# Relu attention on eight cores: which engine moves which score item, the order of the products with v, and an inversion in three parts

## What was changed

The even items (the first of a round) are moved out by ScalarE and the odd ones by VectorE. The four matmuls with v of a round go head by head: item i for head 0, item i+1 for head 0, item i for head 1, item i+1 for head 1. Each head has its own semaphore to TensorE and back, so VectorE saves head 0 after head 0's last product alone, and the next group's products of a head wait for that head's save alone. The inversion is cut into its three instructions, one after each of the moves of t = 2, 4 and 6. VectorE's save, its adding of the projection and its statistics follow the moves of t = 1, 1 and 5 instead of 0, 0 and 4; ScalarE's save follows that of t = 0 instead of 1.

```diff
     def pair_free(r):
...
         elif n % 2 == 0:
+            e.wait_ge(s["ev_act"], n // 2 + 1)
+        else:
             e.wait_ge(s["ev_dve"], n // 2 + 1)
-        else:
-            e.wait_ge(s["ev_act"], n // 2 + 1)
...
-    def weigh(i):
+    def weigh(i, j):
+
         g, t = i // 16, i % 16
-        if i % 2 == 0:
-            e.wait_ge(s["ev_dve"], i // 2 + 1)
-        else:
-            e.wait_ge(s["ev_act"], i // 2 + 1)
+        if j == 0:
+            e.wait_ge(s[("ev_act", "ev_dve")[i % 2]], i // 2 + 1)
         if t == 0 and g >= 1:
-            e.wait_ge(s["ua_set"], g)
-            e.wait_ge(s["ub_set"], g)
-        for j in range(2):
-            ins = e.matmul(bank(k, 6 + j), va[:, t, g % 8, 64 * j:64 * j + 128], ws[:, i % 4, j * 512:(j + 1) * 512],
-                           start=(t == 0), stop=(t == 15))
-        ins.then_inc(s["av_mm"], 1)
+            e.wait_ge(s[("ua_set", "ub_set")[j]], g)
+        e.matmul(bank(k, 6 + j), va[:, t, g % 8, 64 * j:64 * j + 128], ws[:, i % 4, j * 512:(j + 1) * 512],
+                 start=(t == 0), stop=(t == 15)).then_inc(s[("ava_mm", "av_mm")[j]], 1)
...
-        weigh(i)
-        weigh(i + 1)
+        for j in range(2):
+            weigh(i, j)
+            weigh(i + 1, j)
...
     def save(g):                                   # VectorE
-        e.wait_ge(s["av_mm"], 16 * (g + 1))
+        e.wait_ge(s["ava_mm"], 16 * (g + 1))
...
-    for i in range(0, 512, 2):                     # VectorE
+    for i in range(1, 512, 2):
         g, t = i // 16, i % 16
         evict(i)
-        if t == 0 and g >= 1:
+        if t == 1 and g >= 1:
             save(g - 1)
             if g >= 9 and g % 2 == 1:
                 y_evict((g - 9) // 2)
-        if t == 4 and g >= 9 and g % 2 == 1:
+        if t == 5 and g >= 9 and g % 2 == 1:
             y_stats((g - 9) // 2)
...
+    def invert(g, part):
+
+        if part == 0:
+            e.wait_ge(s["ua_set"], g + 1)
+            if g >= 1:
+                e.wait_ge(s["o_set"], 2 * g)
+            own.mark(e.activation(den[0:64, :], us[64:128, 2 * (g % 2), :], AF.Ln, bias=b["eps"][64:128, 1:2]))
+        elif part == 1:
+            e.wait_ge(s["ub_set"], g + 1)
+            own.mark(e.activation(den[64:128, :], us[0:64, 2 * (g % 2) + 1, :], AF.Ln, bias=b["eps"][0:64, 1:2]))
+        else:
+            own.settle()
+            e.activation(den, den, AF.Exp, scale=-1.0).then_inc(s["rr_set"], 1)
...
-    for i in range(1, 512, 2):                     # ScalarE
+    for i in range(0, 512, 2):
         g, t = i // 16, i % 16
         evict(i)
-        if t == 1 and g >= 1:
+        if t == 0 and g >= 1:
             save(g - 1)
-        if t == 3 and g >= 1:
-            invert(g - 1)
-        if t == 7 and g >= 9 and g % 2 == 1:
+        if t in (2, 4, 6) and g >= 1:
+            invert(g - 1, t // 2 - 1)
+        if t == 8 and g >= 9 and g % 2 == 1:
             y_rstd((g - 9) // 2)
     save(31)
-    invert(31)
+    for part in range(3):
+        invert(31, part)
```

More of the change, by code:

```diff
@@ L172 @@
     "wv_in", "wq_in", "wk_in", "ones_set", "qkv_mm", "qkv_dve", "qkv_act",
-    "wout_in", "xc_in0", "xc_in1", "xc_in2", "xc_in3", "xc_in4", "xc_in5", "gb_in", "xc_set", "sc_mm", "ev_dve", "ev_act", "av_mm", "ua_set", "ub_set", "rr_set", "o_set",
+    "wout_in", "xc_in0", "xc_in1", "xc_in2", "xc_in3", "xc_in4", "xc_in5", "gb_in", "xc_set", "sc_mm", "ev_dve", "ev_act", "ava_mm", "av_mm", "ua_set", "ub_set", "rr_set", "o_set",
     "y_mm", "y_ev", "y_var", "y_rstd", "y_norm", "s_mul", "s_set", "s_out0", "s_out1", "s_out2", "s_out3", "s_out4", "s_out5",
```

## The computation

```python
def kernel_func(q, k):
    scores = jnp.einsum('bhqd,bhkd->bhqk', q, k) / jnp.sqrt(jnp.asarray(HD, q.dtype))
    w = jax.nn.relu(scores)
    return w / (jnp.sum(w, axis=-1, keepdims=True) + KERN_EPS)
...
attn = kernel_func(q, k)
out = jnp.einsum('bhqk,bhkd->bhqd', attn, v)
out = out.transpose(0, 2, 1, 3).reshape(Bx, Sx, D)
out = out @ w_out + b_out
...
x = x + s * g      # s: attention branch after its norm, g: silu of the feed-forward branch
```

## Baseline

| what | value |
|---|---|
| time, median of 3 runs | 2378.05 us (2377.7 to 2381.66) |
| profiled execution: its own time, its span | 2382.22 us, 2380.7 us |
| busy over the span: PE, DVE, ACT, POOL | 89%, 50%, 40%, 32% |
| attention stage, 212 to 702 us: busy PE, DVE, ACT | 453.28, 359.37, 339.89 us of 490 |
| granted TensorE clock in that stretch | 1.00 |
| move by VectorE (L629), 256 of them | mean 1223 ns |
| move by ScalarE (L692), 256 of them | mean 1021 ns |
| matmul with v (L572) and of scores (L559), 1024 of each | mean 382 ns each |

### Profiler output for the unedited kernel

One profiled execution on the slowest core, in us unless ns is written; L12 is line 12 of the kernel. 1 busy time (PEld: TensorE's weight loads), 2 busy tenths in 40 slices (PEclk: granted clock), 3 DMA queues, 4 the chain that ended last, 5 costly groups with the idle time before them and its releaser, 6 DMA issues.

```text
span 2380.7 us, 38426 instructions; the slowest of 8 cores (2366.1 to 2380.7 us)
## 1 busy us (share of the span) xinstructions
PE 2121.9 (89%) x12720; PEld 1003.4 (42%) x12720; DVE 1192.3 (50%) x1690; ACT 947.8 (40%) x1625; POOL 764.9 (32%) x601
## 2 busy tenths in 40 slices
PE   4999999999996778879999999967878799999998
PEld 2443223233233455554444444434555444444443
DVE  3414777777766777874221112147778742211236
ACT  2413776666753565553210111045555532101121
POOL 1000134445555455542510310124444325103111
PEclk9999999999997999989999999979889899999999
DMA  9604301110124300013860345200000139503449
GB/s 214 175 1 101 68 1 36 36 36 36 37 68 127 100 13 15 12 40 67 139 105 1 59 75 101 47 25 15 12 14 14 40 65 146 98 1 62 80 139 308
DMA packets 53403, 162.32 MB, mean 68 GB/s; under 512 B 6016, under 2 KB 6784, under 8 KB 52704
## 3 DMA queue, kind: packets, MB, share of 16 engines
q0 software_dynamic: 30560, 90.19, 21.4%
q1 hardware_dynamic: 20352, 61.29, 7.9%
q10 hardware_dynamic: 2304, 8.39, 0.9%
HBM read 199.70 MB, written 25.17 MB: 94 GB/s over the span
## 4 chain that ended last, share of the span: by engine, by line
PE 75%; DVE 10%; issue 7%; DMA 5%; ACT 3%; DVEq 0%; POOL 0%; ACTq 0%; SPq 0%; POOLq 0%
PE psum L1615 25%; PE psum L1635 10%; PE psum L572 9%; PE psum L903 6%; PE psum L559 5%; PE psum L464 5%; PE psum L962 3%; PE psum L361 2%; PE psum L579 2%; PE psum L1047 2%; PE psum L1005 2%; DVE wst L629 2%; DMA sf<-scr_s 2%; DVE nm L1118 1%; DMA w<-wv_a 1%
## 5 line engine op out<-in xcount | busy, mean ns | idle before, releaser
L1615 PE MATMUL psum<-h2T,w1b 128*128 128x512 bf16 x2752 | 596.6, 379 | 3.7 <-DVE z L1754 3.1
L1615 PEld LDWEIGHTS psum<-h2T,w1b 128*128 128x128 bf16 x2752 | 268.5, 98 | 327.0 <-issue 5.6
L629 DVE TENSOR_SCALAR wst<-psum 128x1024 bf16<-128x1024 f32 x256 | 310.9, 1223 | 96.2 <-PE psum L559 96.1
L1687 ACT ACTIVATE gel<-psum,b1g 128x512 f32<-128x512 f32 (+1 forms) x176 | 111.3, 683 | 608.9 <-PE psum L1615 608.8
L692 ACT ACTIVATE wst<-psum 128x1024 bf16<-128x1024 f32 x256 | 258.2, 1021 | 142.9 <-PE psum L559 142.9
L1237 ACT ACTIVATE attn<-psum,nm 128x640 bf16<-128x640 f32 (+4 forms) x256 | 185.9, 726 | 247.3 <-DVE nm L1118 244.0
L572 PE MATMUL psum<-wst,va 128*128 128x512 bf16 x1024 | 269.0, 382 | 12.0 <-DVE us L636 8.5
L1741 DVE SCALAR_TENSOR_TENSOR h4a<-psum,b1a,gel 128x512 bf16<-128x512 f32 x136 | 96.0, 747 | 362.2 <-ACT gel L1687 361.8
L1635 PE MATMUL psum<-w2b,h4a 128*128 128x512 bf16 x1088 | 240.3, 380 | 0.0
L1005 PE MATMUL psum<-kz,qr 128*128 128x128 bf16 (+1 forms) x752 | 161.2, 263 | 78.6 <-DVE atT L1111 78.1
L1491 POOL DMA_DIRECT2D w1b<-w_f x88 | 48.5, 552 | 535.3 <-PE psum L1615 530.6
(11 more groups left out here) (119 smaller groups left out, 2722.2 us busy)
## 6 DMA issues: line engine op xcount, KB each, us to landing
w1b<-w_f POOLq DMA_DIRECT2D x84, 512.0 KB, 5.4
w2b<-w_f POOLq DMA_DIRECT2D x22, 512.0 KB, 9.3
xr<-x SPq DMA_DIRECT2D x16, 512.0 KB, 6.9
scr_xn<-xr ACTq DMA_DIRECT2D x16, 512.0 KB, 5.4
yx<-scr_xn SPq DMA_DIRECT2D x16, 512.0 KB, 3.4
scr_s<-yx SPq DMA_DIRECT2D x16, 512.0 KB, 2.6
z<-scr_xn SPq DMA_DIRECT2D x16, 512.0 KB, 7.5
xf<-x POOLq DMA_DIRECT2D x16, 512.0 KB, 7.1
```

Of the source, the lines that this page charges most:

```text
L629: e.tensor_scalar(ws[:, i % 4, :], bank(k, 2 * (ring_item(i) % 3), 2), 0.0, None, ALU.max).then_inc(s["ev_dve"], 1)
L1615: ins = e.matmul(pair[:, nch * 512:(nch + 1) * 512], w[:, kk, ag * 128:(ag + 1) * 128], h2T[:, kk, half * 1024 + nch * 512:half * 1024 + ( ...
```

## Measured

Run time went down by 0.85%.

The kernel took 2362.94 us (median of five runs) against 2381.66 us of the kernel before on the same chip (also five; the table of times before has the first three). One run of the kernel after, of 2602.92 us, fell in a slower state, in which half of the cores show a granted clock of 0.82 to 0.83 instead of 0.96; the ratio of the times leaves it out and is 0.9915, 95% interval 0.9894 to 0.9935, some 20 us less. The profiled execution took 2356.87 us; its slowest core spans 2355.3 us.

The account below looks back on a forecast made before the run. The prediction took TensorE as the limit in steady stretches of the attention stage, losing time in every second round. Its terms summed to 33 - 6 - 8 = 19 us saved, giving 2360 us, range 2347 to 2374 us.

Parts of the forecast that it names:

- The mechanism of the steady rounds: Attention stage: VectorE's first-item move holds banks for the next round's second score item, losing 0.26 us every second round.
- Its size: Attention stage: nearly every round falls from 1.63 us on average to 1.50 us, 256 x 0.13 = 33 us.
- The inversion: ScalarE, attention stage: three parts in sequence still cost some 0.2 us a group, hardly less than one block did.
- The change of heads: Some 19 changes without a projection: VectorE moves the later item before its save, 0.3 us more each, 6 us.
- The row statistics: VectorE: statistics delay a move that gates a product, about 0.7 us in each of 12 pairs of groups, 8 us.
- The products head by head: Products with v: VectorE gates the second item's product, asked for one matmul earlier; about 0.1 us is left there.
- The opposite case: VectorE's second-item move holds the earlier product every round; 0.13 us not won, added costs remain; about 2388 us; slower 0.10.

## Looking back

### Why the prediction was right, and which of its steps were not

**The main cause.** The time fell because the first item of a round is moved out by the faster engine, while the inversion no longer holds that engine in one block: both together, without the new order of products, bring the attention stage from 503.3 to 477.9 us, and the whole change brings it to 478.6 us. VectorE's save and its work on the projection follow other items in both; their share was not separated. The kernel went from 2381.66 to 2362.94 us, ratio 0.9915.

**The mechanism of the steady rounds was right.** It was forecast that VectorE's move of a round's first item (1223 ns) holds the banks that the second score item of the next round needs, that this costs 0.26 us in every second round, and that ScalarE's 1021 ns would end it. The products with v started 1.76 and 1.50 us apart before and 1.51 to 1.53 us after. Making VectorE's move 200 ns shorter without any swap (832 of 1024 columns, the others left out) also gave rounds of 1.51 to 1.56 us and a stage of 481.8 us. The Trainium skill, "VectorE: DVE Perf Modes", section "The TRN2 errata", gives, from PSUM to SBUF and at one element a cycle, 120 + n cycles at 0.96 GHz for a move of n columns by VectorE and 172 + n at 1.2 GHz by ScalarE: an estimate of 1192 and 997 ns worked out from it. The traces have 1223 and 1021 ns, so the difference between the two engines is about right (202 against 195 ns) and both moves are longer, by 31 and 24 ns. With 192 columns fewer the move took 199 ns less, as the 0.96 GHz of the Trainium skill has it (192 cycles, an estimate of 200 ns).

**Its size was not.** The forecast took all 256 rounds as alternating, 0.13 us each on average, 33 us. Between the starts of the products, 82 rounds on core 3 took 1.74 to 1.77 us before the change, not 128, and one did after it: the inversion, the changes of heads and the projections break the pattern. Summed over all rounds of core 3 that neither end at a change of heads or a projection nor are among the first four after a projection, some 19 us were won.

**The inversion was misjudged.** The forecast was that three parts, at 0.2 us a group, cost hardly less than one block. In the sum that nearly holds: the round that meets the inversion went from about 1.93 to 1.80 us in the first groups, up to the first projection, and from 1.70 to 1.80 us in the later groups that end with a projection, about nothing in all. But without the parts the block would have become worse: it used to delay the second item's move, whose banks and product are wanted two rounds later; after the swap it delays the first item's move, whose banks the next round wants. With the movers swapped and the inversion left in one block, the round that met it took 2.45 us in most such groups, and the stage 497.5 us, 19.6 us more than with the parts. The parts alone, without the swap, gave 499.5 us. The forecast put the whole gain down to the swap; alone it made 5.8 us of 25.4 us.

**The change of heads** was to cost 0.3 us more at some 19 places, 6 us. TensorE's idle time there did grow, from 0.33 to 0.65 us in the first eight groups and from 0.58 to 0.65 us at most later changes, but in the first eight the scores of that same round had lost a quarter of a microsecond before; the whole round went only from some 2.16 to 2.23 us, 1.3 us at all 19.

**The row statistics** were to cost 8 us, because VectorE's move behind them now gates a product. After the change a product waits 0.20 and 0.63 us after each projection, about the 0.7 us forecast; but the kernel before waited there too, 0.74 and 0.58 us for banks that VectorE's moves held. The first four rounds after a projection fell from 7.89 to 7.35 us (mean of the 12 on core 3), so 6.6 us were won where 8 us were charged. A cost was charged without crediting the one that it replaced.

**The products head by head** did what was feared and hoped, both by 0.1 us: the change of heads waits 0.65 us instead of 0.76 us, and two groups with a projection take 29.95 instead of 29.84 us, since the second item's product is wanted earlier. With the products back item by item, the rest of the change kept, the stage is 0.7 us shorter on core 3 and 1.0 us on core 7, which the time cannot show. The opposite case was that this order would eat the gain and give 2388 us (by its own costs of 6 and 8 us on 2378 us it would be 2392 us). It had the right place and a cost far too large: steady rounds show no such wait.

So the forecast sum, 33 - 6 - 8 = 19 us, stood on a gain that was too large and costs that were too large. On core 3 about 6.6 us were won in the rounds after the projections, 1.3 us lost at the changes of heads and 19 us won in the other rounds; the stage became 24.7 us shorter there, and the measured ratio makes it 15 to 25 us. The direction was right by its reason; that the time came out within 3 us of the forecast is in part luck, because the errors of the terms cancelled.

### What to carry to other kernels

When two engines share the emptying of a ring of banks, look which of the two the next write waits for, and give that place to the faster mover; a difference of 0.2 us in one move was worth 0.25 us in every second round. Before moving an engine to a place without slack, cut up whatever else that engine does in one piece: here the swap without the cut was worth a quarter of the swap with it. And when a cost is charged to a change, read in the same rows what it replaces.

### What the runs showed that I had not expected

Two changes that are worth 5.8 and 3.8 us of the stage alone (the second 5.4 us on a core without a late first group) were worth 25.4 us together. A wait can also hide in an engine's busy time: TensorE's busy time in the stage fell from 466.88 to 452.63 us with the same 2304 matmuls at the same granted clock.
